# Four edits between a graph build and ten propagation hops: in-degrees, the load of x, the first features, and a loop written out

### Which function is being tuned?

```python
deg_out = jax.ops.segment_sum(ones, src, num_segments=n)
deg_in = jax.ops.segment_sum(ones, dst, num_segments=n)
norm_src = jnp.clip(deg_out, 1.0) ** (-0.5)
norm_dst = jnp.clip(deg_in, 1.0) ** (-0.5)
h0 = features
h = features
for _ in range(K_LAYERS):                       # 10
    msg = (h * norm_src[:, None])[src]
    agg = jax.ops.segment_sum(msg, dst, num_segments=n)
    h = (1.0 - ALPHA) * (agg * norm_dst[:, None]) + ALPHA * h0
...
x = _layernorm(x + _L0_gnn_ref(x, src, dst), axis=-1)
x = _layernorm(x + _L1_gnn_ref(x, edge_index, edge_attr_32, ...), axis=-1)
x = _layernorm(x + _L2_gnn_ref(x, ...), axis=-1)
x = _layernorm(x + _L3_gnn_ref(x, edge_index, ...), axis=-1)
```

### Which lines change?

The in-degrees are no longer fp32 products with the 65 rows of eaT and a selecting column; the upper halves of row 64's fp32 words are read as bf16, one row deep, and 23 of the 25 products ask only for the first 21 groups. The flag's limit on a count falls from 2048 to 255. Out-degrees go into the norms straight from PSUM. x arrives padded and in the layout of its tile from the host, in one DMA that is issued within the last build group, and some build tiles are placed anew so that its tile's memory is free by then. ScalarE takes one square root on a constant ahead of the norms. The norms and the first GH are made before VectorE reads the flag, and once more in the general path. The first block of hop 0 takes its products in the order in which GH's groups arrive. The loop over hops 0 to 7 is written out on all engines, and the weights of later layers are prepared in hop 0 instead of hop 8, the transposed wlr with them.

```diff
-    MOST = 2048.0
+    MOST = 255.0
+    DONE = (G - 1) * WG * W // P
...
+            sp.wait_ge(s_lo, (G - 1) * NU)
+            sp.wait_ge(s_oht, G)
+            sp.wait_ge(s_pl, 2 * G)
+            sp.dma_start(xs[:], x).then_inc(s_x, 16)
             sp.wait_ge(s_degacc, 1)
             sp.wait_ge(s_eaev, G)
-            sp.wait_ge(s_xpad, 1)
-            sp.dma_start(xs[:, 0:T - 1, :], x[0:(T - 1) * P, :].rearrange("(t p) d -> p t d", p=P)).then_inc(s_x, 16)
-            sp.dma_start(xs[0:LAST, T - 1, :], x[(T - 1) * P:N, :]).then_inc(s_x, 16)
...
-            act.wait_ge(s_dmax, 1)
+            act.activation(small[0:1, 60:61], onesP[0:1, :], ACT.Sqrt)
+            act.wait_ge(s_dmax, 2)
             act.activation(nrm[:, 0:2, :], nrm[:, 2:4, :], ACT.Sqrt).then_inc(s_dsq, 1)
-            with act.Fori(0, 4) as i:
-                for par in range(2):
-                    for b in range(NB):
-                        low(i * 2 + par, b)
-            for b in range(NB):
-                low(8, b)
+            act.wait_ge(s_flag, 1)
+            dense = act.value_load(flag[0:1, 0:1], min_val=0, max_val=1)
+            with act.If(dense == 0):
+                act.wait_ge(g_dmax, 1)
+                act.activation(nrm[:, 0:2, :], nrm[:, 2:4, :], ACT.Sqrt).then_inc(g_dsq, 1)
+            for kk in range(9):
+                for b in range(NB):
+                    low(kk, b)
...
             v.wait_ge(s_deg, 1)
-            v.tensor_copy(dego[:], pdeg[:, 0:T]).then_inc(s_degacc, 1)
+            v.tensor_scalar(nrm[:, 2, :], pdeg[:, 0:T], 1.0, None, ALU.max).then_inc(s_dmax, 1)
+            v.tensor_reduce(chk[:, 2:3], pdeg[:, 0:T], AX, ALU.add).then_inc(s_degacc, 1)
             v.sem_inc(s_free, NB)
-            WL = 16 * 16
-            v.wait_ge(s_w, WL)
-            v.wait_ge(s_x, 64)
-
-            c.add(v.tensor_scalar(weS[DE:2 * DE, :], weS[DE:2 * DE, :], 1.0 / LO, None, ALU.mult))
             v.wait_ge(s_t7, 1)
+            v.tensor_scalar(nrm[:, 3, :], bank[:, 7, 0:T], 1.0, None, ALU.max).then_inc(s_dmax, 1)
+            v.wait_ge(s_dmax, 2)
...
+            v.wait_ge(s_dsq, 1)
+            norms()
             v.wait_ge(s_chks, 1)
...
             v.tensor_copy(flag[:, 0:1], chk1[:, 2:3]).then_inc(s_flag, 1)
+            v.wait_ge(s_x, 16)
+            first(True)
+            more_norms()
+            v.sem_inc(s_nrm, 1)
             v.wait_ge(s_flag, 1)
             dense = v.value_load(flag[0:1, 0:1], min_val=0, max_val=1)
...
-            with v.Fori(0, 4) as i:
-                c.loop(i, 2 * NB * 2)
-                for par in range(2):
-                    general_hop(i * 2 + par)
-                    for b in range(NB):
-                        l0_block(i * 2 + par, b, 1 - par)
-                c.end(4)
-            general_hop(8)
...
+            general_hop(0)
             for b in range(NB):
-                l0_block(8, b, 1)
+                l0_block(0, b, 1)
                 if 1 <= b <= 4:
                     weights(b - 1)
+            for kk in range(1, 9):
+                general_hop(kk)
+                for b in range(NB):
+                    l0_block(kk, b, 1 - kk % 2)
...
-            WL = 16 * 16
-            pe.wait_ge(s_w, WL)
-            pe.wait_ge(s_eaev, G)
+            counts = eaT[D:S1].bitcast(BF16).rearrange("p (c e) -> p c e", e=2)[:, :, 1]
+            pe.wait_ge(s_ones, 3)
+            for t in range(T):
+                if t in (0, DONE):
+                    pe.wait_ge(s_eaev, G - 1 if t < DONE else G)
+                last = pe.matmul(bank[:, 7, t:t + 1], counts[:, t * P:(t + 1) * P], one16[D:S1, :], start=t == 0, stop=t == T - 1)
+            last.then_inc(s_t7, 1)
             pe.wait_ge(s_degacc, 1)
-            pe.wait_ge(s_cst, 3)
-
-            for t in range(T):
-                pe.matmul(bank[:, 7, t:t + 1], eaT[0:S1, t * P:(t + 1) * P], row64[:], start=t == 0, stop=False)
-            pe.matmul(bank[:, 7, P:P + D], wlr[:], ident[0:D, 0:D], start=False, stop=True).then_inc(s_t7, 1)
...
-            pe.wait_ge(s_nrm, 1)
-
...
             def dense_hop(kk, par, after):
                 for b, (t0, n) in enumerate(BL):
                     pe.wait_ge(s_free, kk * NB + (b + 1))
+                    if isinstance(kk, int) and kk == 0 and b == 0:
+                        for s_, (a_, m_) in enumerate(BL):
+                            pe.wait_ge(s_gh, s_ + 1)
+                            for jj in range(n):
+                                for t in range(a_, a_ + m_):
+                                    last = pe.matmul(bank[:, b, jj * 2 * D:(jj + 1) * 2 * D], C[:, t, (t0 + jj) * P:(t0 + jj + 1) * P], GH[:, par, t, :],
+                                                     start=t == 0 and jj == 0, stop=jj == n - 1 and t == T - 1)
+                        last.then_inc(s_agg, 1)
+                        continue
...
-            with pe.Fori(0, 4) as i:
-                for par in range(2):
-                    hop(i * 2 + par, par, gathered(par, i))
-            hop(8, 0, gathered(8), squares)
+            hop(0, 0, gathered(0), squares)
+            for kk in range(1, 9):
+                hop(kk, kk % 2, gathered(kk))
             hop(9, 1, gathered(9))
```

More of the change, by code:

```diff
@@ L39, in gnn_kernel @@
 def gnn_kernel(nc, x, dst, edges, We, be, W1, b1, gamma, beta, W2, b2, Wl, bl, Wr, br, Wg, att_s, att_d, bias_g, out):
-    N, D = x.shape
+    N, D = out.shape
     E = dst.shape[0]
@@ L101, in gnn_kernel @@
         starts_row = sb("starts_row", [1, 256], I32)
-        dego = sb("dego", [P, T], F32)
         ones = sb("ones", [1, P], F32)
@@ L123, in gnn_kernel @@
         onesP = sb("onesP", [P, 1], F32)
+        one16 = sb("one16", [P, 1], BF16)
         chk = sb("chk", [P, 3], F32)
@@ L130, in bb @@
                 return built.enter_context(nc.sbuf_tensor(name, shape, dt))
+            woff = bb("woff", [P, WG, K], F32)
+            ki = bb("ki", [P, 2, WG, K], I32)
+            dl16 = bb("dl16", [P, WG, K], F16)
+            kt1 = bb("kt1", [P, WG, K], F16)
+            tv16 = bb("tv16", [P, WG, K], F16)
+            raw = bb("raw", [P, 2, WG, K, EC], I32)
             iota_p = bb("iota_p", [P, P], F16)
@@ L135, in gnn_kernel @@
             iota_t = bb("iota_t", [P, T, 2], F16)
-            woff = bb("woff", [P, WG, K], F32)
             with ExitStack() as search:
@@ L148, in gnn_kernel @@
                 st_i = tb("st_i", [P, 2], I32)
-            raw = bb("raw", [P, 2, WG, K, EC], I32)
             ohp = bb("ohp", [P, SLOTS * U, K, P], F16)
@@ L154, in gnn_kernel @@
             eahl = bb("eahl", [P, NC, 2 * DE + 1], F16)
-            ki = bb("ki", [P, 2, WG, K], I32)
             key2 = bb("key2", [P, 2, WG, K, 2], F16)
             pl2 = bb("pl2", [P, 2, WG, K, 2], F16)
-            dl16 = bb("dl16", [P, WG, K], F16)
-            kt1 = bb("kt1", [P, WG, K], F16)
-            tv16 = bb("tv16", [P, WG, K], F16)
         xs = sb("xs", [P, T, D], F32)
@@ L327, in before, with gathered @@
             return max(same) + 1 if same else 0
-        def gathered(kk, i=None):
-            return (g_gath[2 + (kk - 8) // 4], (kk - 8) % 4) if i is None else (g_gath[kk], i)
+        def gathered(kk):
+            return (g_gath[kk // 4], kk % 4)
         g_gathd = sem("g_gathd")
@@ L362, in gnn_kernel @@
         s_x = sem("s_x")
-        s_xpad = sem("s_xpad")
         s_cst = sem("s_cst")
@@ L415, in gnn_kernel @@
         s_fhi = sem("s_fhi")
+        g_again = sem("g_again")
+        g_dmax = sem("g_dmax")
+        g_dsq = sem("g_dsq")
+        s_att = sem("s_att")
         g_xt = sem("g_xt")
@@ L418, in gnn_kernel @@
         g_vF = sem("g_vF")
+        g_vN = sem("g_vN")
         s_eaev = sem("s_eaev")
@@ L455, in _ @@
                         load_half(g, par, half)
+            sp.wait_ge(s_lo, (G - 1) * NU)
+            sp.wait_ge(s_oht, G)
+            sp.wait_ge(s_pl, 2 * G)
+            sp.dma_start(xs[:], x).then_inc(s_x, 16)
             sp.wait_ge(s_degacc, 1)
             sp.wait_ge(s_eaev, G)
-            sp.wait_ge(s_xpad, 1)
-            sp.dma_start(xs[:, 0:T - 1, :], x[0:(T - 1) * P, :].rearrange("(t p) d -> p t d", p=P)).then_inc(s_x, 16)
-            sp.dma_start(xs[0:LAST, T - 1, :], x[(T - 1) * P:N, :]).then_inc(s_x, 16)
             for e, a_ in enumerate((att_s, att_d)):
-                sp.dma_start(att[:, e], a_.to_broadcast([P, H, D])).then_inc(s_x, 16)
+                sp.dma_start(att[:, e], a_.to_broadcast([P, H, D])).then_inc(s_att, 16)
             sp.wait_ge(s_flag, 1)
@@ L475, in _ @@
                 chunks(0)
+                sp.wait_ge(g_again, 1)
             def general_hop(kk, par):
@@ L483, in general_hop @@
                     chunks(kk + 1)
-            with sp.Fori(0, 4) as i:
-                for par in range(2):
-                    general_hop(i * 2 + par, par)
-            for kk in range(8, 13):
+            for kk in range(13):
                 general_hop(kk, kk % 2)
@@ L519, in _ @@
             pool.memset(onesP[:], 1.0).then_inc(s_ones, 1)
```

(111 more changed lines are left out.)

### Where does the old version spend its time?

How to read it: one execution, slowest core, us unless ns; L and a number is a source line. 1 busy time by engine, 2 the same in 40 slices (tenths; PEclk the granted TensorE clock), 3 DMA queues, 4 the chain that set the end, 5 groups by cost and what they waited for, 6 DMA issues and landing times.

```text
span 1371.7 us, 41245 instructions
## 1 busy us (share of the span) xinstructions
PE 1188.4 (87%) x16976; PEld 1119.0 (82%) x16976; DVE 884.5 (64%) x2403; ACT 634.3 (46%) x1250; POOL 63.2 (5%) x113
## 2 busy tenths in 40 slices
PE   0688778886989999899999599689989989998997
PEld 0578777786989999899988499579978978997996
DVE  1999999984334424344561633677777877777786
ACT  0676666660000000000011201478777878787886
POOL 2000000000111101111000011100000000000000
PEclk9867876766999999999999599799999999999999
DMA  1544444411000000000000000000000000000000
GB/s 29 79 64 66 61 64 67 61 24 25 3 3 2 3 3 2 3 2 3 3 2 2 1 2 3 2 1 2 1 2 2 1 2 2 2 2 1 6 12 11
DMA packets 136693, 21.52 MB, mean 16 GB/s; under 512 B 136088, under 2 KB 136505, under 8 KB 136537
## 3 DMA queue, kind: packets, MB, share of 16 engines
q1 hardware_dynamic: 135188, 18.73, 9.1%
q10 hardware_dynamic: 1252, 0.31, 0.1%
q0 software_dynamic: 96, 0.16, 0.0%
HBM read 18.39 MB, written 0.80 MB: 14 GB/s over the span
## 4 chain that ended last, share of the span: by engine, by line
PE 62%; DVE 26%; issue 5%; ACT 4%; DMA 1%; SPq 0%; DVEq 0%; POOL 0%; ACTq 0%; POOLq 0%
PE bank L1607 33%; PE bank L1732 16%; PE bank L1728 9%; DVE ohk L923 7%; DVE ohp L925 4%; DVE raw L913 2%; DVE Mr L1388 2%; ACT Mr L834 2%; ACT F L797 1%; DVE F L1297 1%; DVE eaT L1289 1%; PE bank L1723 1%; PE bank L1538 1%; DVE xs L1150 1%; DVE ohj L883 1%
## 5 line engine op out<-in xcount | busy, mean ns | idle before, releaser
L1607 PE MATMUL bank<-GH,C 128*128 128x128 f16 x8125 | 467.4, 221 | 30.7 <-DVE GH L1051 23.4
L1607 PEld LDWEIGHTS bank<-GH,C 128*128 128x128 f16 x8125 | 464.4, 99 | 36.0 <-DVE GH L1051 22.6
L1732 PE MATMUL bank<-F,Mr 128*128 128x260 f16 (+1 forms) x2538 | 365.3, 274 | 11.8 <-DVE Mr L1388 8.8
L834 ACT ACTIVATE Mr<-eaT,steep 128x640 f16<-128x640 f32 x433 | 325.8, 822 | 36.4 <-PE bank L1732 35.7
L1388 DVE TENSOR_TENSOR Mr<-Mr,C 128x640 f16<-128x640 f16 x433 | 199.1, 487 | 100.4 <-ACT Mr L834 98.7
L1732 PEld LDWEIGHTS bank<-F,Mr 128*128 128x128 f16 x2538 | 225.8, 98 | 36.3 <-DVE Mr L1388 8.1
L1728 PE MATMUL bank<-FN,C 128*128 128x130 f16 x2500 | 232.6, 221 | 0.3 <-DVE r L1306 0.3
L708 ACT ACTIVATE plo<-bank 128x256 f32<-128x256 f32 (+1 forms) x91 | 32.8, 360 | 427.6 <-PE bank L1607 427.6
L1068 DVE TENSOR_TENSOR S<-bank,plo 128x256 f32<-128x256 f32 (+1 forms) x91 | 35.9, 394 | 275.1 <-ACT plo L708 275.1
L1728 PEld LDWEIGHTS bank<-FN,C 128*128 128x128 f16 x2500 | 186.2, 98 | 13.6 <-DVE r L1306 0.8
L1523 PE MATMUL bank<-ohk,ohp 128*128 128x100 f16 (+3 forms) x1210 | 158.2, 280 | 10.5 <-ACT C L668 6.5
(11 more groups left out here) (222 smaller groups left out, 877.6 us busy)
## 6 DMA issues: line engine op xcount, KB each, us to landing
raw<-in_edges_dram SPq DMA_DIRECT2D x242, 68.0 KB, 2.1
xs<-in_x_dram SPq DMA_DIRECT2D x1, 768.0 KB
out_dram<-xs SPq DMA_DIRECT2D x4, 160.0 KB
wg<-in_L_gnn_W_dram ACTq DMA_DIRECT2D x2, 64.0 KB
z<-in_L_gnn_att_src_dram SPq DMA_DIRECT2D x1, 128.0 KB
z<-in_L_gnn_att_dst_dram SPq DMA_DIRECT2D x1, 128.0 KB
out_dram<-xs SPq DMA_DIRECT2D x1, 128.0 KB
wts<-in_L_gnn_W_dram ACTq DMA_DIRECT2D x3, 16.0 KB
```

What stands on the lines that cost most here:

```text
L834: act.activation(Mr[:, mi % RB, :], nadS, ACT.Sigmoid, bias=steep[:, h, t:t + 1], scale=-STEEP / XS).then_inc(s_step, 1)
L1607: last = pe.matmul(bank[:, b, jj * 2 * D:(jj + 1) * 2 * D], C[:, t, (t0 + jj) * P:(t0 + jj + 1) * P], GH[:, par, t, :], start=t == 0 and j ...
L1732: return pe.matmul(bank[:, k, a_:z_], Mr[:, mi % RB, j * P:(j + 1) * P], F[:, t, a_:z_], start=start, stop=t == T - 1)
```

### How fast was the old version?

| What | Before |
|---|---|
| Time, median of 3 runs | 1373.35 us (1371.07 to 1373.67) |
| Profiled execution: its time, its span | 1373.54 us, 1371.7 us |
| TensorE products busy | 1188.4 us, 87% of the span |
| TensorE weight loads busy | 1119.0 us, 82% |
| VectorE busy | 884.5 us, 64% |
| ScalarE busy | 634.3 us, 46% |
| GpSimd busy | 63.2 us, 5% |
| Hop products (line 1607): busy, idle before them | 467.4 us, 30.7 us |
| Chain that ended last: TensorE, VectorE, issue | 62%, 26%, 5% |

### Faster or slower?

The edit saved 3.1% of the run time.

The changed kernel takes 1330.97 us (median of four runs, 1330.08 to 1335.05) against 1373.51 us of the kernel before in the same session: a ratio of 0.9693, 95% interval 0.968 to 0.9706. That is 42.5 us less, and the profiled spans differ by as much, 1371.7 against 1329.1 us.

The account below looks back on a forecast made before the run. The prediction took TensorE to set the end around the change. It summed 15 us before the first hop and 23 us at the back edges to 38 us, so 1335 us, likely between 1328 and 1348.

Parts of the forecast that it names:

- The back edges: Hop loop's three back edges on TensorE: written out, idle time and lower clock should go, gaining 17 + 6 us.
- slow products: Products behind each back edge run at a fallen clock: some 2.3 us an edge, 7 in all, counted as 6.
- strongest case against the forecast: TensorE waits for instructions at each of eight written-out hops: about 1397 us; chance of slower 0.03.
- The way into hop 0: From the build to the first block's end: faster in-degrees and products following feature groups gain about 15 us.
- the flag about 4 us after the build: Between build and first hop: in-degrees, norms and flag take about 4 us, so features begin near 310.
- the reserve of two microseconds for TensorE's branch: At hop 0's first block: the branch might cost TensorE two more, ending the block near 320.
- The old end of the block: Hop 0's first block before the change: ended near 334, from 327.51 plus 100 products, partly at half clock.
- Off the path: Loading x early and preparing weights in hop 0 instead of 8 were counted as off the path.

### Why was the prediction right, and where it was not?

The forecast was 1335 us, 38 us less; the measured 1330.97 us are 42.5 us less. The main cause is the time that TensorE stood still or ran at a low clock around the hop products, whose number did not change. Two places make it up. The three jumps back (back edges) of TensorE's hop loop, now written out, gave 24.5 us by the traces; with the loop of the old kernel written out on TensorE alone, the time fell from 1374.44 to 1350.08 us. The stretch from the last eviction (ScalarE's copy of the last build group's sums) to the end of hop 0's first block became 17.0 us shorter; of it the largest single part is the in-degrees: with the fp32 in-degree products put back into the changed kernel that block ends 9.5 us later, and the time was 1344.86 us. The last 1.1 us lie behind the ten hops, and no part of the change explains them.

**The back edges: forecast 23 us, found 24.5.** The forecast read the idle time at the three edges, 5.55 us at one of them, and the slow products behind each, 57.6 ns against 55.7 ns at full clock. The trace after has 5930 products in one row at 55.9 ns. The Trainium skill ("TensorE: Matmul & The Clock Gate", section "Wait — 56ns, not 53.3ns?") gives 55.6 ns for a product of 128 columns at 2.4 GHz; the traces agree to 0.3 ns. The six idle pieces of the three edges sum to 3.45 + 2.10 + 3.02 + 2.75 + 3.35 + 2.41 = 17.1 us; the other 7.4 us, by difference, are the slower products behind the gaps, where the granted clock had fallen to 0.50. The forecast had read 7 us of slow products, 2.3 an edge (the rows that it names give 2.4 and 2.9), and counted 6, in case a little stayed; nothing stayed.

That it is TensorE's own jump and not a wait for features was inferred from the trace and is now shown from both sides: with only TensorE written out, all gaps went though the other engines kept their loops; with a single jump back put into the changed kernel, one gap of 4.70 us appeared at the jump and nowhere else, the stretch from hop 0's second block to the wait in hop 10 took 6.2 us more in all, and the time was 1338.7 us. The profile's name for the releaser of the first half of a gap, VectorE's last feature group, was misleading; in the second half no engine did any work.

What TensorE does in the gap is shown in part. The trace has a DMA queue of the kind "instruction"; with TensorE's loop alone written out it moved 119 packets of 16 KB instead of 126, and with one jump back put into the changed kernel 121 instead of 119. The extra packets start at the gaps, in the kernel with one jump both within half a microsecond of the gap's beginning. So instructions are fetched again at each jump. That TensorE stands still until they are there fits this but is argued: those two packets took about 1.8 us each, the gap 4.70 us. The Trainium skill ("Runtime: NRT & Kernel Launch", section "Instruction fetch mechanics") says that an engine prefetches its instructions in sequence, and that a taken branch to a target outside its window makes it wait for a DMA of that place. What the runs show fits: a gap with instruction packets at jumps far back, and no gap at the hop borders of straight code.

**Straight code did not bring a wait at every hop.** That TensorE might wait for instructions at each of the eight hops, as it does at a back edge, was the strongest case against the forecast, with 1397 us. Each written-out hop still jumps over its general path, and no border from hop 0 to hop 10 shows a gap.

**The way into hop 0: forecast 15 us, found 17.** The forecast had the flag about 4 us after the build and the features near 310; they began at 309. It put the block's end at 318 to 320 and the trace has 317.84, so that the reserve of two microseconds for TensorE's branch was not needed: the first product began 0.45 us after the first group was ready. The old end of the block was set near 334 and was 334.86. This is the term that was too small, by 2 us. The forecast counted in-degrees, norms and flag, and not ScalarE's table load of 1.28 us, which was hidden by the in-degrees before and is in the chain after; its 4 us were large enough to hold it.

**"Off the path" was wrong for the load of x.** The forecast put the early load with the parts that change nothing. In the trace before, x was indeed no limit, since the in-degrees took 10.09 us meanwhile and the features began only at 321.75. But the change makes the features ready to begin 3.3 us after the last eviction, and a load issued then takes 4.7 us. With the load put back behind the eviction VectorE waited for it and the first block ended 2.6 us later, 1.5 us of it a later first product and the rest a slower block; with its old layout as well, 3.9 us. Each of these two kernels was timed once, at 1334.02 and 1335.01 us. The sum did not suffer, since it had counted with x being there. The step that failed is that the trace of before was asked whether a wait ends last, and not the path that the change leaves.

The parts put back one by one (9.5 us for the in-degrees, 4.1 us for taking the first block as its groups arrive, 3.9 us for the load) sum to 17.5 us, close to the 17.0 us of the stretch. They overlap: behind slow in-degrees a late load of x would be hidden again. Putting the features ahead of VectorE's branch, taking the out-degrees straight from PSUM and moving the weights were not tried alone.

### What carries over to other kernels?

Read a loop's back edge as a cost of its own on the engine that sets the time: look for a gap before the first products of an iteration that the borders inside the iteration do not have, and add to it the products that run at the lower clock behind it. Then see whether packets of the instruction queue start in that gap. When a change makes a stretch several times shorter, ask of each transfer and each table load whether it is still hidden by what is left, because each has a claim to be the next limit. A block whose input arrives in pieces can take its products in the order of arrival. Here this cost nothing, since its products took longer (7.25 us) than the other six pieces took to follow the first (6.2 us).

### What did the runs show of the hardware?

One jump back of TensorE over a body of several hops cost 4.70 to 5.77 us of standing still, and then some 1.5 to 2.5 us through the lower clock (6.2 us in all for the one edge, less 4.70; and 7.4 us for three edges). The gap did not always look the same: in the kernel before, a single product ran in the midst of it at each of the three edges, and with one edge in the changed kernel there was none. In the kernel before, one packet of instructions started in each part of the gap; with the one edge both started at its beginning. Why is open. Three jumps took 7 such packets of 16 KB more than straight code (126 against 119), one jump 2 more (121 against 119).

The fifty fp32 instructions with one column and 65 rows took 8.77, 10.09 and 10.40 us in three kernels, about 0.2 us each, at a granted clock of 0.63, 0.54 and 0.52; 25 bf16 products with one column and one row took 0.94 us, 38 ns each, at a clock of 1.00. So the clock has a share in the difference. ScalarE's table load took 1.28 us, and the next activation began 0.02 us after it.
